# Quads of q and k loaded by kind in place of by half of the partitions, and the late constant rows sent ahead of the first shift

## The chip, the cores and the metric

The kernel runs on one core of one Trainium2 chip. The metric is the device time of one execution in microseconds; the kernel before was timed in three runs, of which the median counts. One execution was profiled. The engines are named as the profile names them: PE is TensorE (PEld its weight loads), DVE is VectorE, ACT is ScalarE, POOL is GpSimd, SP is SyncE, whose queue issues all transfers of this kernel.

## What is computed

A block of three parts on x of 2 x 512 x 512 in float32: half a gated feed-forward, an attention with 32 heads of 16, and the same half feed-forward again.

```
x = x + 0.5 * ffn(layernorm(x))
x = x + attn(layernorm(x))
x = x + 0.5 * ffn(layernorm(x))

attn: q, k, v = split(clip(x @ w_qkv.T, -8, 8))
      q, k = layernorm(q) * q_w + q_b, layernorm(k) * k_w + k_b      # over all 512 columns
      scores = q k^T / 4 + slope[head] * (key - query), keys after the query masked
      softmax(scores) @ v, then @ w_out.T
```

## The kernel before, in words

Products are made in three passes of float32 pieces (a high part, a low part, their cross products). The attention stands between the two feed-forwards and is what the change touches.

q and k come out of the projection by tiles of 128 tokens, are normalised, turned and split into high and low parts (`staged`). SP writes each tile to a scratch tensor in HBM (`stacks`) by `write_staged`, four copies of 256 KB to a tile, and loads from there the operands of the scores: a *quad* is what two groups of four heads need, 1.5 MB, and has one of four places in `ring`. A place holds, along the partitions, two heads' worth of contraction rows: rows 0 to 63 for e = 0, 64 to 127 for e = 1. Of each 64 rows 48 are parts of q (index 0 of the tile) or of k (index 1), which `load_quad` brings; four to six are constants for the position bias, which `load_constant` brings from `con_rows` once for each place; and two more on the q side, rows 52 and 53, are the shift, minus the row maximum in two parts.

The scores are made twice. `first_scores` (line 1238, with `mask_first`, line 1262) gives the maxima, which VectorE takes (lines 977 and 980) and splits (`shift`), TensorE turns (`turn_shift`, line 1295), ScalarE copies to `m_t` (line 744) and SP copies by `load_shift` (line 449, four copies of 4 KB) into the ring. `second_scores` (line 1248) has the shift in its contraction, so that ScalarE can take the exponentials (line 736) straight from it; `mask_second` (also line 1262) comes ahead of it, and waits for the group's shift at i = 0. Step s of the loop has the second scores of group s - 2 and the first scores of group s, in five units each (i = 0 to 4); so the shift of group G, turned in step G + 1, is needed at the start of step G + 2.

SP's order is written out by hand in `attention_loads`: the constants of places 0 and 1, the writes of the first batch's four tiles, quads 0 and 1, the writes of tile 4, and then for each step the shift, constants, half a quad and parts of a tile's writes. All of it goes into one queue, and SP waits in this order too. `first_scores` of a quad waits until all of that quad and its constants have landed (`quad_loaded`, one count for each place). What a step loads stands in tables; the first number of a pair is the quad, the second its half:

```
HALVES_AT = {1: ((2, 0),), 2: ((2, 1),), 3: ((3, 0),), 4: ((3, 1),), 6: ((4, 0), (4, 1)), 7: ((5, 0),), 8: ((5, 1),),
             9: ((6, 0),), 10: ((6, 1),), 11: ((7, 0),), 12: ((7, 1),)}
WRITES_AT = {1: ((5, (0, 1)),), 2: ((5, (2, 3)),), 3: ((6, (0, 1)),), 4: ((6, (2, 3)),), 5: ((7, range(4)),)}
```

In that loop s counts from 1 and its shift is that of group s - 1.

Of the kernel before, what the change touches and what calls it, by code (L numbers as in the profile page):

```python
# [24 lines left out]
F32 = mybir.dt.float32  # L25
# [7 lines left out]
HD = D // H  # L33
KC = D // P
TILES = B * S // P
# [18 lines left out]
RINGS = 4  # L54
ROWS = 64
# [65 lines left out]
STEPS = range(NG + 2)  # L121
WO_AT = {9: 0, 10: 1}
GU_AT = {14: 0, 15: 1}
LATE_CONSTANTS = {1: 2, 3: 3}
HALVES_AT = {1: ((2, 0),), 2: ((2, 1),), 3: ((3, 0),), 4: ((3, 1),), 6: ((4, 0), (4, 1)), 7: ((5, 0),), 8: ((5, 1),),
             9: ((6, 0),), 10: ((6, 1),), 11: ((7, 0),), 12: ((7, 1),)}
WRITES_AT = {1: ((5, (0, 1)),), 2: ((5, (2, 3)),), 3: ((6, (0, 1)),), 4: ((6, (2, 3)),), 5: ((7, range(4)),)}
# [38 lines left out]
def quad_of(G):  # L166

    return G // 2


def phys_of(Q):

    return Q % RINGS
# [7 lines left out]
def block_of(G, j):  # L181

    return 2 * (G % 2) + j
# [7 lines left out]
def build(nc, x_in, w_gu, w_down, w_qkv, w_out, ln_w, qk_norm, con, out):  # L191
    persistent = ExitStack()
    with persistent:
        def sem(name):
            return persistent.enter_context(nc.semaphore(name))
# [3 lines left out]
        def at(offset, name, shape, dt=F32):  # L199
            return nc.alloc_sbuf_tensor_at(name, shape, dt, offset=offset)  # L200
# [51 lines left out]
        ring = [at(offset, f"ring{p}", [P, 2, QT, KC, P], F32R) for p, offset in enumerate((88960, 105344, 163776, 180160))]  # L252
# [24 lines left out]
        stacks = nc.dram_tensor("stacks", (B, 2, 8, 2 * HD, KC * S), F32R, kind="Internal").ap()  # L277
# [35 lines left out]
        qk_done = sem("qk_done")  # L313
# [11 lines left out]
        quad_loaded = [sem(f"quad_loaded{p}") for p in range(RINGS)]  # L325
# [33 lines left out]
        def updates_before(f):  # L359

            return f * (FFN_UPDATES + ATT_UPDATES)
# [19 lines left out]
        def piece_source(p):  # L381
            kind, _, c = p
            if kind == "gu":
                return w_gu[c], PIECE
            if kind == "wd":
                return w_down[c], D
            return {"qk": w_qkv[c], "v": w_qkv[4 + c % 2], "wo": w_out[c % 2]}[kind], PIECE
# [16 lines left out]
        @block.sync  # L404
        def _(sp):
            def load_piece(n):

                sp.wait_ge(piece_lo, n - RAW + 1)
                source, size = piece_source(pieces[n])
                sp.dma_start(raw[:, n % RAW, 0:size], source).then_inc(raw_loaded[n % RAW], 16)  # L410

            def write_staged(t, parts=range(4)):

                b, s = t // QT, t % QT
                sp.wait_ge(z_staged, 2 * (t + 1))
                for kind in parts:
                    a, row = ((0, 0), (0, HD), (1, HD), (1, 0))[kind]
                    sp.dma_start(stacks[b, a, :, row:row + HD, 512 * s:512 * s + 512].bitcast(F32),
                                 staged[:, s, kind].rearrange("p k n -> p (k n)").bitcast(F32)).then_inc(written[s], 16)

            def load_constant(p, e):

                for a, n in ((0, 4), (1, CON_ROWS - 4)):
                    rows = slice(ROWS * e + 3 * HD, ROWS * e + 3 * HD + n)
                    sp.dma_start(ring[p][rows, a].rearrange("p t k n -> p (t k n)").bitcast(F32),
                                 con_rows[2 * p + e, 4 * a:4 * a + n].bitcast(F32)).then_inc(quad_loaded[p], 16)

            def load_quad(Q, e):

                b, i, p = Q // 4, Q % 4, phys_of(Q)  # L430
                if Q in (2, 3):
                    sp.wait_ge(qk_done, 2 * TILES)
                elif Q >= RINGS:
                    sp.wait_ge(b_filled, NU * (2 * (Q - RINGS) + 2))
                for s in range(QT):
                    sp.wait_ge(written[s], WRITES * (b + 1))
                for a, to, row, n in ((0, 0, 0, HD), (0, HD, 0, 2 * HD), (1, 0, 0, 2 * HD), (1, 2 * HD, HD, HD)):
                    rows = slice(ROWS * e + to, ROWS * e + to + n)
                    sp.dma_start(ring[p][rows, a].rearrange("p t k n -> p (t k n)").bitcast(F32),
                                 stacks[b, a, 2 * i + e, row:row + n].bitcast(F32)).then_inc(quad_loaded[p], 16)  # L440
            def load_shift(G):

                p = phys_of(quad_of(G))
                sp.wait_ge(m_taken, G + 1)
                for e in range(2):
                    rows = slice(ROWS * e + SCORED, ROWS * e + SHIFTED)
                    for j in range(2):
                        first = HD * e + 8 * j
                        sp.dma_start(ring[p][rows, 0, :, block_of(G, j), :].bitcast(F32),
                                     m_t[first:first + 8, G % 2, :].bitcast(F32)).then_inc(shift_loaded[G % 2], 16)  # L450

            def attention_loads():

                sp.wait_ge(x_updated, FFN_UPDATES)
                sp.wait_ge(con_saved, 16)
                for p in range(2):
                    load_constant(p, 0)
                    load_constant(p, 1)
                for t in range(QT):
                    write_staged(t)  # L460
                for Q in range(2):
                    for e in range(2):
                        load_quad(Q, e)
                write_staged(QT)
                for s in range(1, NG + 1):
                    load_shift(s - 1)
                    if s in LATE_CONSTANTS:
                        load_constant(LATE_CONSTANTS[s], 0)
                        load_constant(LATE_CONSTANTS[s], 1)
                    for Q, e in HALVES_AT.get(s, ()):  # L470
                        load_quad(Q, e)
                    for t, parts in WRITES_AT.get(s, ()):
                        write_staged(t, parts)
                    if s == 11:
                        load_piece(piece_no["gu", 1, 1])
                        load_piece(piece_no["wd", 1, 0])

            for t in range(TILES):
                sp.dma_start(x[:, t, :], x_in[t * P:(t + 1) * P, :]).then_inc(x_loaded[t], 16)
                if t == 0:  # L480
                    sp.dma_start(lnw_row[:, :], ln_w.broadcast_to([P, D])).then_inc(lnw_loaded, 16)
                if 1 <= t <= RAW:
                    source, n = piece_source(pieces[t - 1])
                    sp.dma_start(raw[:, t - 1, 0:n], source).then_inc(raw_loaded[t - 1], 16)
            sp.dma_start(con_rows.bitcast(F32), con).then_inc(con_saved, 16)
            sp.dma_start(wb[:, :, :], qk_norm).then_inc(wb_loaded, 16)
            for n, p in enumerate(pieces):
                if n < RAW or p == ("wd", 1, 0):
                    continue
                if p == ("gu", 1, 1):  # L490
                    attention_loads()
                else:
                    load_piece(n)
            base = updates_before(1) + TILES
            for t in range(TILES):

                sp.wait_ge(x_updated, base + t + 1)
                sp.dma_start(out[t * P:(t + 1) * P, :], x[:, t, :]).then_inc(stored, 16)
            sp.wait_ge(stored, 16 * TILES)
# [960 lines left out]
```

## Time and profile before

| | |
|---|---|
| timed runs | 760.82, 759.23, 757.16 us; median 759.23 |
| profiled execution | 756.44 us, of which the span of the instructions is 754.6 |
| PE busy | 721.9 us, 96% of the span |
| DVE, POOL, ACT busy | 308.1, 268.6, 221.8 us |
| mean granted clock | 0.993 |
| transfers | 53.93 MB, mean 71 GB/s |

The attention steps lie between about 318 and 505 us; the second feed-forward follows to the end. A time in a view counts from the start of the span. The profiled execution lies 0.1% below the fastest of the timed runs.

### The profile page before, as it was taken

Reading aid. Unit: us, or ns where it says so; the run is one execution under the profiler, and the core shown is the slowest. Engines: PE = TensorE matmul, PEld = TensorE weight load, DVE = VectorE, ACT = ScalarE, POOL = GpSimd, SP = SyncE. Lnnn points to the kernel's source line nnn. Section 1 sums busy time; section 2 is a strip of 40 time slices with the busy share of each in tenths; the row PEclk is TensorE's granted clock in tenths of the full one; section 3 lists DMA queues with packets and bytes.
Section 4 is the critical chain, followed back from the end, with each engine's and each line's share of the span. In section 5 each row is a group of like instructions: output and inputs, shape, how many; then the busy total and the mean of one; then the engine's idle time right before and its main releaser. Section 6 shows DMA issues by size and latency. Waiting matters only on the chain.

```text
span 754.6 us, 10821 instructions
## 1 busy us (share of the span) xinstructions
PE 721.9 (96%) x4346; PEld 547.3 (73%) x4346; DVE 308.1 (41%) x507; ACT 221.8 (29%) x360; POOL 268.6 (36%) x244
## 2 busy tenths in 40 slices
PE   3999999999999999997899999989999999999998
PEld 1788888888888888863455565567888888888886
DVE  6521211122135576475787876737222111212111
ACT  4412210021201156614555644664121200111200
POOL 4666640056447266600041010104654510266400
PEclk9999999999999999997999999999999999999999
DMA  7122110012112215856765450010312200031011
GB/s 258 43 83 83 56 58 15 1 64 62 59 61 104 74 29 163 165 119 125 142 141 97 101 114 2 8 39 1 100 54 84 70 14 1 1 111 43 1 56 56
DMA packets 19602, 53.93 MB, mean 71 GB/s; under 512 B 2944, under 2 KB 3456, under 8 KB 17920
## 3 DMA queue, kind: packets, MB, share of 16 engines
q1 hardware_dynamic: 19552, 53.23, 26.0%
q8 instruction: 35, 0.57, 0.3%
q14 instruction: 15, 0.12, 0.1%
HBM read 42.48 MB, written 11.14 MB: 71 GB/s over the span
## 4 chain that ended last, share of the span: by engine, by line
PE 86%; DVE 4%; DMA 3%; ACT 3%; issue 2%; SPq 1%; POOL 1%; ACTq 0%; DVEq 0%
PE ps L1073 23%; PE ps L1075 23%; PE ps L1074 23%; PE ps L1312 4%; DMA ring<-m_t 2%; PE ps L1262 2%; ACT probs L736 2%; PE ps L1238 2%; DVE row_max L980 2%; PE ps L1248 1%; PE ps L1349 1%; PE ps L1325 1%; PE ps L1356 1%; DMA x<-x_in 1%; PE ps L1350 1%
## 5 line engine op out<-in xcount | busy, mean ns | idle before, releaser
L1073 PE MATMUL ps<-xt_hi,gu_hi 128*128 128x512 f32 x448 | 177.3, 396 | 0.2 <-issue 0.2
L1075 PE MATMUL ps<-xt_lo,gu_hi 128*128 128x512 f32 x448 | 176.6, 394 | 0.0
L1074 PE MATMUL ps<-xt_hi,gu_lo 128*128 128x512 f32 x448 | 176.0, 393 | 0.0
L582 POOL TENSOR_TENSOR act_lo<-act_f,act_hi 128x512 fp32r<-128x512 f32 x56 | 72.6, 1296 | 182.3 <-ACT act_hi L684 181.6
L903 DVE TENSOR_TENSOR act_f<-ps,silu_g 128x512 f32<-128x512 f32 x56 | 38.8, 692 | 229.4 <-PE ps L1075 136.9
L674 ACT ACTIVATE silu_g<-ps 128x512 f32<-128x512 f32 x56 | 33.6, 599 | 304.9 <-PE ps L1075 304.9
L736 ACT ACTIVATE probs<-ps 128x1024 f32<-128x1024 f32 x80 | 80.4, 1024 | 65.9 <-PE ps L1248 65.9
L1073 PEld LDWEIGHTS ps<-xt_hi,gu_hi 128*128 128x128 f32 x448 | 84.2, 188 | 19.9 <-issue 1.3
L1074 PEld LDWEIGHTS ps<-xt_hi,gu_lo 128*128 128x128 f32 x448 | 84.2, 188 | 19.3
L1075 PEld LDWEIGHTS ps<-xt_lo,gu_hi 128*128 128x128 f32 x448 | 84.2, 188 | 19.2
L980 DVE TENSOR_REDUCE row_max<-ps 128x2 f32<-128x768 f32 (+1 forms) x96 | 79.1, 865 | 30.3 <-PE ps L1262 30.2
L1073 PE MATMUL ps<-wd_hi,act_hi 128*128 128x512 f32 x224 | 88.4, 395 | 0.0
L1075 PE MATMUL ps<-wd_lo,act_hi 128*128 128x512 f32 x224 | 88.0, 393 | 0.0
L1074 PE MATMUL ps<-wd_hi,act_lo 128*128 128x512 f32 x224 | 87.9, 392 | 0.0
L558 POOL TENSOR_TENSOR gu_lo<-raw,gu_hi 128x1024 fp32r<-128x1024 f32 x28 | 69.4, 2479 | 41.5 <-DVE gu_hi L863 39.0
L892 DVE SCALAR_TENSOR_TENSOR x<-ps,x 128x512 f32<-128x512 f32 x40 | 27.6, 691 | 126.8 <-PE ps L1075 118.3
L1075 PEld LDWEIGHTS ps<-wd_lo,act_hi 128*128 128x128 f32 x224 | 42.1, 188 | 9.6
L1074 PEld LDWEIGHTS ps<-wd_hi,act_lo 128*128 128x128 f32 x224 | 42.1, 188 | 9.4
L1073 PEld LDWEIGHTS ps<-wd_hi,act_hi 128*128 128x128 f32 x224 | 42.1, 188 | 9.3
L1312 PE MATMUL ps<-probs,vext 128*17 128x256 f32 (+3 forms) x512 | 45.5, 453 | 2.4 <-ACT probs L736 2.4
L1238 PE MATMUL ps<-ring 52*128 52x512 f32 (+3 forms) x256 | 37.1, 349 | 4.2 <-ACT probs L736 3.5
L558 POOL TENSOR_TENSOR wd_lo<-raw,wd_hi 128x512 fp32r<-128x512 f32 x28 | 36.4, 1303 | 8.9 <-ACT wd_hi L658 6.0
(105 smaller groups left out, 860.1 us busy)
## 6 DMA issues: line engine op xcount, KB each, us to landing
raw<-w_gu SPq DMA_DIRECT2D x28, 512.0 KB, 3.2
stacks<-staged SPq DMA_DIRECT2D x32, 256.0 KB
ring<-stacks SPq DMA_DIRECT2D x32, 256.0 KB
raw<-w_down SPq DMA_DIRECT2D x28, 256.0 KB, 2.6
ring<-stacks SPq DMA_DIRECT2D x32, 128.0 KB
raw<-w_qkv SPq DMA_DIRECT2D x6, 512.0 KB, 3.2
x<-x_in SPq DMA_DIRECT2D x8, 256.0 KB, 7.5
out<-x SPq DMA_DIRECT2D x8, 256.0 KB, 2.0
```

Source lines behind the costliest of these rows:

```text
L558: nc.gpsimd.tensor_tensor(lo, v, hi.bitcast(F32), ALU.subtract).then_inc(piece_lo, 1)
L582: nc.gpsimd.tensor_tensor(act_los[f][:, slot_of(c), at], act_fs[f][:, n % 2, :], act_his[f][:, slot_of(c), at].bitcast(F32), ALU.subtract) ...
L674: nc.scalar.activation(silu_gs[f][:, n % 2, :], ps[:, 2 * (n % 2), :], ACT.Silu).then_inc(silu_done, 1)
L736: nc.scalar.activation(probs[:, idx % PROBS, 0:2 * w].rearrange("p (e n) -> p e n", e=2), ps[:, bank:bank + 2, 0:w], ACT.Exp).then_inc(exp ...
L892: nc.vector.scalar_tensor_tensor(out=x[:, t, :], in0=ps[:, bank, :], scalar=scale, in1=x[:, t, :], op0=ALU.mult, op1=ALU.add).then_inc(x_u ...
L903: nc.vector.tensor_tensor(act_fs[f][:, n % 2, :], ps[:, 2 * (n % 2) + 1, :], silu_gs[f][:, n % 2, :], ALU.mult).then_inc(act_f_ready, 1)
L980: last = nc.vector.tensor_reduce(row_max[:, G % 2, :, j, qt], ps[:, bank:bank + 2, col:col + w], mybir.AxisListType.X, ALU.max)
L1073: nc.tensor.matmul(dst, w[0], v[0], start=first, stop=False)
L1074: nc.tensor.matmul(dst, w[1], v[0], start=False, stop=False)
L1075: return nc.tensor.matmul(dst, w[0], v[1], start=False, stop=last)
L1238: nc.tensor.matmul(ps[:, bank + e, col:col + w].rearrange("p (t n) -> p t n", n=P), ring[p][rows, 0, qt, block_of(G, j), :], ring[p][rows, ...
L1312: last = nc.tensor.matmul(ps[32 * s:32 * s + VW, PV, kc * P:S], vext[:, b, kc, head_of(G, e, j), :], probs[:, (NU * G + i) % PROBS, e * wi ...
```

## The change

`load_quad` loads a quad's q in one half and its k in the other; within a half the copies alternate between the two halves of the partitions (e = 0 and e = 1). Before, a half was all of e = 0 or all of e = 1, q first and then k. The copies themselves are the same eight to a quad, with the same sizes and the same count for the semaphore. The constants of places 2 and 3, loaded before in steps 1 and 3 behind a shift, are loaded ahead of the first shift, behind the writes of tile 4, and wait for the last q and k product, whose weights had that memory.

```diff
-LATE_CONSTANTS = {1: 2, 3: 3}
...
             def load_constant(p, e):
 
+                if p >= 2:
+                    sp.wait_ge(qk_done, 2 * TILES)
                 for a, n in ((0, 4), (1, CON_ROWS - 4)):
...
-            def load_quad(Q, e):
+            def load_quad(Q, a):
...
-                for a, to, row, n in ((0, 0, 0, HD), (0, HD, 0, 2 * HD), (1, 0, 0, 2 * HD), (1, 2 * HD, HD, HD)):
-                    rows = slice(ROWS * e + to, ROWS * e + to + n)
-                    sp.dma_start(ring[p][rows, a].rearrange("p t k n -> p (t k n)").bitcast(F32),
-                                 stacks[b, a, 2 * i + e, row:row + n].bitcast(F32)).then_inc(quad_loaded[p], 16)
+                for to, row, n in (((0, 0, HD), (HD, 0, 2 * HD)), ((0, 0, 2 * HD), (2 * HD, HD, HD)))[a]:
+                    for e in range(2):
+                        rows = slice(ROWS * e + to, ROWS * e + to + n)
+                        sp.dma_start(ring[p][rows, a].rearrange("p t k n -> p (t k n)").bitcast(F32),
+                                     stacks[b, a, 2 * i + e, row:row + n].bitcast(F32)).then_inc(quad_loaded[p], 16)
...
                 for Q in range(2):
-                    for e in range(2):
-                        load_quad(Q, e)
+                    for a in range(2):
+                        load_quad(Q, a)
                 write_staged(QT)
+                for p in range(2, RINGS):
+                    load_constant(p, 0)
+                    load_constant(p, 1)
                 for s in range(1, NG + 1):
                     load_shift(s - 1)
-                    if s in LATE_CONSTANTS:
-                        load_constant(LATE_CONSTANTS[s], 0)
-                        load_constant(LATE_CONSTANTS[s], 1)
-                    for Q, e in HALVES_AT.get(s, ()):
-                        load_quad(Q, e)
+                    for Q, a in HALVES_AT.get(s, ()):
+                        load_quad(Q, a)
```

On SP the stretch from tile 4's writes (`stacks<-staged`) to the second shift reads so before; `ring0` to `ring3` are the four places, `ring0_88<-m_t_98` is a shift of group 0 or 1, and a number of rows by 2048 columns is the shape of a copy:

```order
L418 DMA stacks<-staged_85 8x16x512 x3
L449 DMA ring0_88<-m_t_98 2x4x128 [waits m_taken]
L449 DMA ring0_88<-m_t_98 2x4x128 x3
L425 DMA ring2_90<-con_rows 4x2048
L425 DMA ring2_90<-con_rows 6x2048
L425 DMA ring2_90<-con_rows 4x2048
L425 DMA ring2_90<-con_rows 6x2048
L439 DMA ring2_90<-stacks 16x2048 [waits written2,written1,written3,written0,qk_done]
L439 DMA ring2_90<-stacks 32x2048 x2
L439 DMA ring2_90<-stacks 16x2048
```

And so of the change, from the same writes to the end of the first half quad:

```order
L417 DMA stacks<-staged_85 8x16x512 x3
L426 DMA ring2_90<-con_rows 4x2048 [waits qk_done]
L426 DMA ring2_90<-con_rows 6x2048
L426 DMA ring2_90<-con_rows 4x2048 [waits qk_done]
L426 DMA ring2_90<-con_rows 6x2048
L426 DMA ring3_91<-con_rows 4x2048 [waits qk_done]
L426 DMA ring3_91<-con_rows 6x2048
L426 DMA ring3_91<-con_rows 4x2048 [waits qk_done]
L426 DMA ring3_91<-con_rows 6x2048
L451 DMA ring0_88<-m_t_98 2x4x128 [waits m_taken]
L451 DMA ring0_88<-m_t_98 2x4x128 x3
L441 DMA ring2_90<-stacks 16x2048 [waits written2,written1,written3,written0,qk_done]
```

The constants of place 2 have moved from behind the first shift to ahead of it, those of place 3 with them from two steps later. The second place is step 3 before, with the shift of group 2 and what is queued behind it up to the shift of group 3:

```order
L449 DMA ring1_89<-m_t_98 2x4x128 [waits m_taken]
L449 DMA ring1_89<-m_t_98 2x4x128 x3
L425 DMA ring3_91<-con_rows 4x2048
L425 DMA ring3_91<-con_rows 6x2048
L425 DMA ring3_91<-con_rows 4x2048
L425 DMA ring3_91<-con_rows 6x2048
L439 DMA ring3_91<-stacks 16x2048 [waits written2,written1,written3,written0,qk_done]
L439 DMA ring3_91<-stacks 32x2048 x2
L439 DMA ring3_91<-stacks 16x2048
```

The same step of the change:

```order
L451 DMA ring1_89<-m_t_98 2x4x128 [waits m_taken]
L451 DMA ring1_89<-m_t_98 2x4x128 x3
L441 DMA ring3_91<-stacks 16x2048 [waits written2,written1,written3,written0,qk_done]
L441 DMA ring3_91<-stacks 16x2048
L441 DMA ring3_91<-stacks 32x2048 x2
```

The four constant copies are gone from it, and the half quad is now two copies of 16 rows, one for each half of the partitions, and then two of 32. No other engine's order differs.

## Rows read from the trace of the kernel before

**Rows 1.** The page: span, and the chain that ended last, by engine.

```profile
span 754.6 us, 10821 instructions
...
PE 86%; DVE 4%; DMA 3%; ACT 3%; issue 2%; SPq 1%; POOL 1%; ACTq 0%; DVEq 0%
```

**Rows 2.** Waits of all engines: us in total, times, longest us.

```profile
PEld ps L1262 <- DMA ring<-m_t: 7.0, 3, 3.0
...
PE ps L1262 <- DMA ring<-m_t: 6.1, 3, 2.8
```

**Rows 3.** The chain in order of time, attention steps: start us, us, what.

```profile
342.69 7.66 DMA ring<-m_t
...
366.92 5.51 DMA ring<-m_t
...
394.94 5.59 DMA ring<-m_t
```

**Rows 4.** Timeline of SP's issues, merged: start us, us, line, what, count.

```profile
255.81 2.65 SPq L425 DMA_DIRECT2D ring<-con_rows  x8
...
313.46 2.44 SPq L418 DMA_DIRECT2D stacks<-staged  x4
332.07 2.67 SPq L449 DMA_DIRECT2D ring<-m_t  x4
334.79 1.44 SPq L425 DMA_DIRECT2D ring<-con_rows  x4
336.41 1.69 SPq L439 DMA_DIRECT2D ring<-stacks  x4
338.14 1.29 SPq L418 DMA_DIRECT2D stacks<-staged  x2
340.65 2.64 SPq L449 DMA_DIRECT2D ring<-m_t  x4
```

**Rows 5.** Timeline of PE: first use of quad 0, and group 0's mask.

```profile
318.51 0.39 PE L1075 MATMUL ps<-v_lo,xt_hi 128*128 128x512 f32 x1
318.82 0.50 PE L1238 MATMUL ps<-ring 52*128 52x512 f32 x2
...
336.63 0.26 PE L1262 MATMUL ps<-before_half,ident_half 64*128 64x64 bf16 x4
```

**Rows 6.** Stretches from mask to mask: us, busy us by engine, PEclk, DMA share, GB/s.

```profile
336.60:347.60 11.00, 8.85 (x98) 4.75 (x97) 8.70 (x13) 5.16 (x6) 0.00 (x0) 0.84 0.92 162
347.60:350.40 2.80, 0.04 (x5) 0.01 (x2) 0.67 (x3) 0.00 (x0) 0.00 (x0) 1.00 0.73 118
350.40:361.70 11.30, 11.05 (x111) 5.63 (x111) 5.93 (x9) 5.86 (x7) 0.00 (x0) 0.70 0.42 97
361.70:370.30 8.60, 8.36 (x113) 4.61 (x109) 6.97 (x12) 5.52 (x7) 0.00 (x0) 1.00 0.83 151
370.30:372.50 2.20, 0.03 (x3) 0.02 (x4) 1.12 (x3) 0.00 (x0) 0.00 (x0) 1.00 1.21 193
372.50:381.10 8.60, 8.30 (x111) 4.85 (x113) 5.94 (x9) 5.48 (x7) 0.00 (x0) 1.00 0.38 91
```

**Rows 7.** Stretches of constants alone, and of tile 4's writes and just behind.

```profile
257.00:263.00 6.00, 6.00 (x32) 5.00 (x31) 2.25 (x6) 1.20 (x2) 0.94 (x2) 1.00 0.26 52
...
325.00:331.00 6.00, 6.00 (x42) 4.21 (x40) 4.07 (x8) 0.00 (x0) 0.00 (x0) 1.00 0.48 173
331.00:332.00 1.00, 0.87 (x9) 0.66 (x8) 0.97 (x4) 0.22 (x1) 0.00 (x0) 1.00 0.02 6
```

**Rows 8.** Stretches of the loads of quads 0 and 1, last column GB/s.

```profile
306.00:310.00 4.00, 4.00 (x24) 3.34 (x23) 3.08 (x5) 2.14 (x5) 2.99 (x4) 1.00 0.93 197
310.00:313.00 3.00, 3.00 (x17) 2.47 (x16) 1.46 (x3) 2.19 (x6) 2.10 (x3) 1.00 0.98 131
313.00:315.00 2.00, 2.00 (x10) 1.65 (x9) 0.20 (x1) 1.97 (x5) 0.72 (x1) 1.00 1.04 197
315.00:318.00 3.00, 3.00 (x16) 2.47 (x16) 0.69 (x1) 1.91 (x6) 1.29 (x1) 1.00 0.99 137
```

## The prediction

> **What bounds the kernel now.** The busy table and the chain that ended last come first: TensorE holds 86% of the chain [rows 1], so only what stops TensorE, or lowers its clock, counts. The list of waits is next, and of it the entries whose releaser is a transfer that the change moves. One kind is there: the mask matmul that opens the second scores of a group waits for the shift rows, `ring<-m_t`, three times, 6.1 us together, the longest 2.8 us [rows 2]. The chain puts them at the shifts of groups 1, 3 and 6: after the last of the four copies was issued the landing took another 7.66, 5.51 and 5.59 us [rows 3]. That is far more than it has to be. Shift 0 was issued from 332.07 at 0.67 us a copy, its last copy therefore near 334.1, and TensorE used it at 336.63 without a wait [rows 4, 5]: 2.5 us at most.
>
> The stretch table prices the waits [rows 6]. A step in the attention takes 8.6 us at full clock (361.7 to 370.3, and 372.5 to 381.1). TensorE stood still for 2.8 us before group 1's shift, and the next step then ran at a mean granted clock of 0.70 (so partly at 1.2 in place of 2.4 GHz) and took 11.3 us. The stop of 2.2 us before group 3's shift left the clock at 1.00. So group 1's late shift costs 2.8 us and 2.7 us of clock, group 3's 2.2 us, group 6's the rest of the 6.1, 1.1 us.
>
> Why they are late: all copies of this stretch go through SP's one queue, and what was issued ahead goes ahead. Ahead of shift 1 stand four constant copies, half a quad and two staged writes, issued from 334.79 to 339.4 [rows 4]. Ahead of shift 3 stands the same; ahead of shift 6 stands a whole quad and no constants. Shifts 2 and 4 have half a quad and two writes ahead of them and nobody waits for them: the late ones of groups 1 and 3 differ from them by the constants. Those are small but slow: eight of them alone, issued from 255.81, kept the queue in traffic until 263, at 52 GB/s, where quads move at 131 to 197 GB/s [rows 4, 7, 8]. I put the eight at 6.3 us, from the first traffic shortly before 257.
>
> **The change, part by part.** *Constants out of the steps.* Four copies leave the queue ahead of shift 1 and four ahead of shift 3, about 3 us of transfer each, and 1.44 us of issue ahead of the half quad [rows 4]. What is left ahead of each is half a quad (768 KB; the pattern of fast and slow stretches comes back every 5 us, I take 4.9) and two writes (512 KB at 173 GB/s, 3.0 us) [rows 7, 8]: 7.9 us, under a step of 8.6. Both waits should go.
>
> *Constants ahead of shift 0.* SP issues them behind the writes of tile 4, which end at 315.9 [rows 4]. The eight issues (2.65 us) delay nothing, since SP stands until 332.07 for the first shift anyhow, and the new wait on the q and k products is met: TensorE is at the v products by 318.82 [rows 5]. The transfers are another matter. The queue is full of quads until 325 and of tile 4's writes until just past 331 (share 0.48, then 0.02) [rows 7]; the empty queue behind them is the only cover, and shift 0 is issued at 332.07. The constants take 331.3 to 337.6, and shift 0 lies behind them. It lands between 337.6 (nothing more) and 340.1 (2.5 us more, the whole of an undisturbed landing); I take 339.1. TensorE wants it at 336.63: a new wait of 2.5 us, bounds 1.0 and 3.5. Behind that matmul on TensorE stand the second scores, the next group's first scores and the turn that yields shift 1; ScalarE's exponentials and VectorE's maxima wait for them.
>
> How long the step lasts after that wait: 8.6 us if the clock holds, 11.3 if it falls as after the 2.8 us stop. The step is 11.0 us long today at 0.84, with TensorE busy for 8.85 of it [rows 6]; the idle part is mostly VectorE in arrears, which catches up in the new wait. The new stop is nearer to 2.8 than to 2.2 us, so I expect a lower clock, and take 10.5. Group 1's mask matmul then starts at 339.1 + 10.5 = 349.6 in place of 350.4: **-0.8 us** (bounds 337.6 + 8.6 = 346.2 and 340.1 + 11.3 = 351.4, that is -4.2 and +1.0). Its shift is there: today it is issued 4.0 us into the step (336.63 to 340.65), so now at 343.1, done at 345.7, landed by 348.2; the queue, 337.6 + 7.9 = 345.5, is clear by then.
>
> *The step after.* With no stop ahead of it, it takes 8.6 in place of 11.3 us: **-2.7 us** (0 if the clock falls all the same). *Group 3's wait:* **-2.2 us**. *A shorter step with the same queue:* 7.9 us of transfers a step leave 0.7 us, and shifts 3 and 4 may be late by 0 to 1 us: **+0.5 us**.
>
> *Order of the quad copies.* The same eight copies with the same bytes, q of both halves and then k of both. Nobody reads a quad before all of it has landed, so the split by kind is worth nothing by itself. Whether copies on the two halves of the partitions run beside each other, the half quads loaded from 306 on show: the rate falls from 197 to 131 GB/s just where the last copy on one half meets the first one on the other (310 to 313, and again 5 us later, 137 from 315 to 318) and recovers to 197 inside a half [rows 8]. Neighbours on opposite halves did not help each other, so I take **0**. The upper end is a doubled rate, below. The first quad has cover: TensorE reached its first scores at 318.82 straight from the v products [rows 5].
>
> The Trainium skill, SBUF — State Buffer, under "Door 1: The DMA port swizzle", gives the two halves of the partitions different ports, for which this change would double the rate; the same page, under "Can I just issue two DMAs to hit both halves?", says no: it measured 6% for two such transfers and calls them serialized. The trace's dip agrees with the second. By 6% the 19 us of quads would end 1.1 us earlier, the new wait would shrink by that, and the sum would be -6.3 us.
>
> **Sum.** -0.8 - 2.7 - 2.2 + 0.5 = **-5.2 us**. The profiled execution took 756.44 us (span 754.6 [rows 1]), so 751.2. The timed runs lie higher, 757.16 to 760.82; from their median of 759.23 it is **754.0 us**. From the attention to the end TensorE stays the chain, so what is gained there is kept.
>
> **Rivals.** *The halves do run together.* The quads of 306 to 325 end up to 9.5 us earlier, and the constants are through before shift 0. No new wait; the waits of groups 1, 3 and 6 go, and the low clock behind the first: -2.8 - 2.7 - 2.2 - 1.1 = -8.8, 750.4 us. Some 3 us off those 19 are enough. For it: partitions 0 to 47 and 64 to 111 share nothing that the trace shows. Against it: the dips. 0.15.
>
> *The waits come back elsewhere.* The queue carries the same bytes, and every step is shorter; with the late end of group 1's start (+1.0), the low clock avoided (-2.7) and group 3's wait gone but shifts 3 and 4 late by 0.7 us each (-2.2 + 1.4), it is -2.5, 756.7 us, which cannot be told from no change: a measurement of this kernel tells 0.5%, 3.8 us. For it: only 0.7 us of room in a step. 0.22.
>
> *Shift 0 much later: slower.* From 335 on the constants run beside the half quad issued behind them, where today's eight ran alone. If the eight take twice as long (12.6 us), the shift lands at 345.4, the step runs at 11.3 and group 1 starts at 356.7: +6.3 - 2.7 - 2.2 + 0.5 = +1.9, 761.1 us. It decides from a landing at 344.3 on (339.1 + 5.2). For it: shift 1 took 7.66 us behind four constants [rows 3]. Against it: the eight alone were through in 6.3. 0.13.
>
> **How the numbers follow.** The forecast has 0.5; of it four fifths lie beyond 3.8 us. Faster: 0.4 + 0.15 = 0.55. Slower by over 0.5%: a good half of the last rival, 0.08. The rest, 0.37, is no change. The range runs from 749.0 (just past the first rival's 750.4) to 760.2 (the +1.0 of a late first shift with nothing gained back); the forecast alone, by its bounds, 750.2 to 757.
>
> **What would show it.** In the list of waits, `ring<-m_t` with a new wait near 336.6 of 1 to 3.5 us, none near 348 or 370, and the one of group 6 at 1.1 us as before. Eight constant copies issued from about 316, and light traffic from 331 to 338. A granted clock of 1.00 in the step after group 1's shift. The quads of 306 to 325 as long as now, with the dips moved. Wrong it would be if the quads end early, if no wait shows near 336.6, or if the clock is low for two steps behind that wait.

## Result: 746.4 us, and the profile after

| | before | after |
|---|---|---|
| median of the timed runs | 759.32 us (756.61 to 761.26, 6 runs) | 746.36 us (745.82 to 748.12, 6 runs) |
| profiled execution | 756.44 us, span 754.6 | 746.41 us, span 744.6 |
| mean granted clock in it | 0.993 | 1.0 |

The ratio is 0.9837, 95% interval 0.9812 to 0.9862: 1.6% faster, 13.0 us by the medians where 5.2 were forecast, and below the range of 749.0 to 760.2. Profile against profile it is 10.0 us. The other 3.0 have no one place: the profiled execution of before lay at the quick end of its runs, which the part on the base of the forecast takes up. Two executions lie far outside all others, the profiled one of e9 below (1170.7 us at a granted clock of 0.563) and one of before beside it (2447.83 us), and the ratios leave them out.

The page of after, span and chain by engine. The transfers, 3% of the chain in [rows 1], are down to 1%:

```profile
span 744.6 us, 10821 instructions
...
PE 90%; DVE 4%; ACT 2%; DMA 1%; issue 1%; POOL 1%; SPq 0%; DVEq 0%; ACTq 0%
```

The waits of after (us in total, times, longest). Lines have moved by two: 1264 is the mask, 1240 the first scores, 1250 the second. Of the three waits of [rows 2] one is left:

```profile
PEld ps L1264 <- DMA ring<-m_t: 0.7, 1, 0.7
PE ps L1264 <- DMA ring<-m_t: 0.4, 1, 0.4
```

The chain of after has one landing of a shift, the one of group 6, where [rows 3] has three:

```profile
386.12 4.37 DMA ring<-m_t
```

SP's timeline of after. The constants are issued at once behind tile 4's writes, as expected, and the step has no constants between the shift and the half quad [rows 4]:

```profile
314.24 2.43 SPq L417 DMA_DIRECT2D stacks<-staged  x4
316.72 4.16 SPq L426 DMA_DIRECT2D ring<-con_rows  x8
332.71 2.70 SPq L451 DMA_DIRECT2D ring<-m_t  x4
335.59 1.70 SPq L441 DMA_DIRECT2D ring<-stacks  x4
337.33 1.30 SPq L417 DMA_DIRECT2D stacks<-staged  x2
341.28 2.65 SPq L451 DMA_DIRECT2D ring<-m_t  x4
```

TensorE's timeline of after at group 0's mask. A wait would stand in brackets behind the row; there is none, where the forecast had 2.5 us [rows 5]:

```profile
336.65 0.60 PE L1083 MATMUL ps<-ident_bf 128*128 128x512 bf16 x2
337.26 0.26 PE L1264 MATMUL ps<-before_half,ident_half 64*128 64x64 bf16 x4
...
338.45 0.49 PE L1240 MATMUL ps<-ring 52*128 52x512 f32 x2 [0.65 <-DVE row_max L982]
...
341.50 0.34 PE L1264 MATMUL ps<-before_half,ident_half 64*128 64x128 bf16 x4 [0.81 <-DVE row_max L982]
```

Stretches of after (us, busy us by engine, granted clock, DMA share, GB/s): the steps from mask to mask as in [rows 6], then the constants and the quads as in [rows 7, 8].

```profile
337.20:346.70 9.50, 7.35 (x98) 4.15 (x97) 8.65 (x13) 5.16 (x6) 0.00 (x0) 1.00 0.64 155
346.70:355.30 8.60, 8.32 (x115) 4.63 (x110) 6.66 (x12) 5.45 (x7) 0.00 (x0) 1.00 0.65 157
355.30:363.90 8.60, 8.35 (x117) 4.68 (x115) 6.98 (x12) 5.52 (x7) 0.00 (x0) 1.00 0.60 167
381.00:390.50 9.50, 8.16 (x113) 4.58 (x109) 8.06 (x12) 5.53 (x7) 7.73 (x5) 1.00 0.82 163
...
329.00:335.00 6.00, 5.88 (x34) 4.17 (x32) 4.26 (x6) 1.55 (x2) 0.00 (x0) 1.00 0.28 61
...
310.00:313.00 3.00, 3.00 (x16) 2.42 (x15) 1.60 (x2) 2.14 (x5) 2.16 (x2) 1.00 1.03 232
313.00:315.00 2.00, 2.00 (x12) 1.70 (x11) 0.69 (x1) 1.42 (x4) 1.29 (x1) 1.00 1.11 193
315.00:318.00 3.00, 3.00 (x17) 2.46 (x16) 0.69 (x1) 1.92 (x6) 1.28 (x1) 1.00 1.01 134
...
307.00:323.00 16.00, 16.00 (x81) 12.49 (x80) 6.96 (x10) 8.55 (x20) 8.01 (x8) 1.00 1.01 197
```

The 10.0 us of the spans come apart by the starts of the groups' masks, before against after:

| stretch | before | after | difference |
|---|---|---|---|
| start of group 0's mask | 336.63 | 337.26 | +0.63 |
| to group 1's | 13.77 (2.76 of it the wait) | 9.49 | -4.28 |
| to group 2's | 11.29 | 8.55 | -2.74 |
| to group 3's | 10.79 (wait 2.17) | 8.56 | -2.23 |
| to group 6's (from 5's) | 10.92 (wait 1.21) | 9.56 (wait 0.37) | -1.36 |

Together -9.98; all other steps are alike to 0.05 us. Of the second row 1.3 us are this execution's luck: the same kernel profiled again (e12 below) also has no wait at group 0, but its step from there to group 1's mask ran at a granted clock of 0.84 (336.6 to 347.4) and took 10.82 us, by its timeline of TensorE:

```profile
336.59 0.26 PE L1264 MATMUL ps<-before_half,ident_half 64*128 64x64 bf16 x4
...
347.41 0.26 PE L1264 MATMUL ps<-before_half,ident_half 64*128 64x64 bf16 x4
```

That execution's span is 745.7 us, 8.9 under before's.

The quads move at 197 GB/s from 307 to 323. The same stretch of the kernel before, in the same columns:

```profile
307.00:323.00 16.00, 16.00 (x86) 12.48 (x84) 6.96 (x10) 8.50 (x20) 7.51 (x7) 1.00 1.03 169
```

By the packets in the trace, the 384 packets of 8 KB of quads 0 and 1 take 17.0 us from the first start to the last end where they took 19.5, at a mean of 0.66 us for one in place of 0.77. Of one profile this rate should not be read too finely: the six that issue the two quads in the new order (after, and e2, e7, e8, e11 and e12 below) show 183 to 197 GB/s.

### The profile page after: what moved, and what is told of

Same layout as the page of the kernel before. It is cut to its first block, busy times and chain, and to the rows that moved or that the text cites. A ratio compares the mean times of both kernels' runs of the same rounds, so it can differ in the third digit from the quotient of the medians.

```text
span 744.6 us, 10821 instructions
## 1 busy us (share of the span) xinstructions
PE 718.3 (96%) x4346; PEld 546.2 (73%) x4346; DVE 309.0 (42%) x507; ACT 221.4 (30%) x360; POOL 268.7 (36%) x244
## 4 chain that ended last, share of the span: by engine, by line
PE 90%; DVE 4%; ACT 2%; DMA 1%; issue 1%; POOL 1%; SPq 0%; DVEq 0%; ACTq 0%
PE ps L1075 24%; PE ps L1077 24%; PE ps L1076 24%; PE ps L1314 4%; PE ps L1264 3%; PE ps L1240 2%; ACT probs L738 2%; DVE row_max L982 2%; PE ps L1250 2%; PE ps L1095 1%; PE ps L1327 1%; PE ps L1351 1%; PE ps L1352 1%; PE ps L1358 1%; PE ps L1164 1%
## 5 line engine op out<-in xcount | busy, mean ns | idle before, releaser
L1314 PE MATMUL ps<-probs,vext 128*17 128x256 f32 (+3 forms) x512 | 43.7, 437 | 2.4 <-ACT probs L738 2.4
```

The costliest lines, as they stand in the source:

```text
L1314: last = nc.tensor.matmul(ps[32 * s:32 * s + VW, PV, kc * P:S], vext[:, b, kc, head_of(G, e, j), :], probs[:, (NU * G + i) % PROBS, e * wi ...
```

## The experiments

All kernels were timed in five rounds. In the table "quads" is the rate from 307 to 323, and the columns of groups give the wait of the mask matmul for its shift in the profiled execution.

| kernel | us (range) | ratio, 95% interval | quads GB/s | gr. 0 | gr. 1 | gr. 3 | gr. 6 |
|---|---|---|---|---|---|---|---|
| before | 758.63 (754.55 to 761.69) | 1 | 169 | 0 | 2.76 | 2.17 | 1.21 |
| e1 constants alone | 748.50 (746.27 to 749.82) | 0.9864, 0.9838 to 0.9890 | 173 | 0.51 | 0 | 0 | 0.93 |
| e2 order alone | 751.02 (749.29 to 757.40) | 0.9909, 0.9874 to 0.9944 | 195 | 0 | 0 | 1.1 | 0 |
| e3 by kind, not alternating | 748.15 (746.31 to 749.66) | 0.9860, 0.9831 to 0.9889 | 180 | 1.66 | 0 | 0 | 0.57 |
| e4 place 2's constants alone | 756.47 (753.32 to 758.56) | 0.9969, 0.9951 to 0.9988 | 162 | 0.28 | 0 | 3.6 | 0 |
| e5 halves and sizes alternate | 747.59 (745.46 to 749.00) | 0.9849, 0.9825 to 0.9873 | 188 | 1.23 | 0 | 0 | 0.28 |
| e6 sizes paired, one half | 752.79 (751.68 to 754.77) | 0.9919, 0.9893 to 0.9945 | 164 | 2.65 | 0 | 0 | 1.78 |
| e7 constants twice | 748.65 (745.98 to 751.16) | 0.9864, 0.9838 to 0.9890 | 191 | 0 | 0 | 0 | 0.41 |
| e8 quad 4 in two steps | 761.60 (759.23 to 765.26) | 1.0043, 1.0021 to 1.0064 | 183 | 0 | 0 | 0 | 0 |
| e10 e1 with gaps filled | 752.09 (746.22 to 755.25) | 0.9887, 0.9850 to 0.9924 | 172 | 0.33 | 0 | 0 | 1.02 |
| e11 e2 with gaps filled | 751.62 (750.79 to 752.82) | 0.9905, 0.9868 to 0.9941 | 188 | 0 | 2.26 | 2.0 | 0.23 |
| e12 the change again | 747.50 (747.28 to 750.01) | 0.9855, 0.9817 to 0.9892 | 190 | 0 | 0 | 0 | 0.28 |

The range of before is that of 17 runs beside e1 to e4; beside e5 to e8 the median was 758.05, beside the last ones 759.64, and the ratios are to those. e9 stands apart, below.

**The two halves of the change.** e1 takes the constants alone, on the order of before:

```diff
             def load_constant(p, e):
+                if p >= 2:
+                    sp.wait_ge(qk_done, 2 * TILES)
...
                 write_staged(QT)
+                for p in range(2, RINGS):
+                    load_constant(p, 0)
+                    load_constant(p, 1)
...
-                    if s in LATE_CONSTANTS:
-                        load_constant(LATE_CONSTANTS[s], 0)
-                        load_constant(LATE_CONSTANTS[s], 1)
```

> The constants of places 2 and 3 ahead of the first shift, the quads in the old order (all of one half of the partitions, then all of the other). Theory A, both parts are needed: the quads of 306 to 325 take 19 us as before, the constants run from 331 to 337 and shift 0 comes late; a wait of TensorE for shift 0 of 1 to 2.5 us near 337, no wait at groups 1 and 3, the one of group 6 at 1.2 us as before; ratio to before 0.988 to 0.994. Theory B, the constants alone did it: no wait at group 0, ratio 0.984 as the whole change.

e2 takes the order of the copies alone, with the constants in steps 1 and 3:

```diff
-            def load_quad(Q, e):
+            def load_quad(Q, a):
...
-                for a, to, row, n in ((0, 0, 0, HD), (0, HD, 0, 2 * HD), (1, 0, 0, 2 * HD), (1, 2 * HD, HD, HD)):
+                for to, row, n in (((0, 0, HD), (HD, 0, 2 * HD)), ((0, 0, 2 * HD), (2 * HD, HD, HD)))[a]:
+                    for e in range(2):
...
```

> The quads by kind and alternating, the constants of places 2 and 3 behind the shifts in steps 1 and 3 as before. Theory A, the order makes the quads faster: those of 306 to 325 take 17 us in place of 19; the wait at group 6 falls from 1.2 to 0.4 us; the waits at groups 1 and 3 are shorter by 0.5 to 1 us each, but there; ratio 0.990 to 0.998. Theory B, the order gives nothing: all three waits as before, ratio 0.998 to 1.002.

Each half is worth most of the whole: by the medians -10.1 us and -7.6, the whole change -13.0. They do not add up because both take the same things away: the step behind group 1's mask is 2.73 us shorter in either profile (8.56 for 11.29), and both shorten the way to group 1 (by 3.24 us in e1 and 1.89 in e2) and to group 3 (2.24 and 1.06). In e1 the waits of groups 1 and 3 are gone, and the forecast's new wait is there, but short; its ratio lies between the two theories. TensorE's timeline of e1, group 0's mask:

```profile
337.53 0.26 PE L1264 MATMUL ps<-before_half,ident_half 64*128 64x64 bf16 x4 [0.51 <-DMA ring<-m_t]
```

The step behind it took 10.5 us, as forecast, at a clock of 0.84, by the stretches of e1:

```profile
337.50:348.00 10.50, 8.85 (x97) 4.64 (x97) 8.10 (x13) 5.16 (x6) 0.00 (x0) 0.84 0.73 158
```

In e2 the wait of group 1's mask matmul is gone as well (its weight load still waited 0.28 us), although the four constants stand ahead of its shift as before. That looked like a gain of the order, but the step ahead of it (to 348.8) had become slower, at a clock of 0.71, by the stretches of e2:

```profile
336.90:348.80 11.90, 9.99 (x98) 5.79 (x97) 8.70 (x13) 5.27 (x6) 0.00 (x0) 0.71 0.87 179
```

Whether the shift was in time, or the step late, e11 decides.

**By kind, but not alternating.** e3 is the whole change with the two loops of `load_quad` exchanged, so that the copies of one half of the partitions follow each other within a kind:

```diff
-                for to, row, n in (((0, 0, HD), (HD, 0, 2 * HD)), ((0, 0, 2 * HD), (2 * HD, HD, HD)))[a]:
-                    for e in range(2):
+                for e in range(2):
+                    for to, row, n in (((0, 0, HD), (HD, 0, 2 * HD)), ((0, 0, 2 * HD), (2 * HD, HD, HD)))[a]:
```

> The whole change, but the copies of a kind don't alternate: 16 and 32 rows of one half of the partitions, then 16 and 32 of the other. Theory A, alternating from copy to copy is what makes the quads faster: they take about 19 us from 306, a wait at group 0 of 1 to 2.5 us, ratio as of the constants alone, 0.988 to 0.994. Theory C, it is enough that q and k come apart, so that each half quad has both halves of the partitions: 17 to 18 us, no wait at group 0, ratio 0.984.

Neither theory came whole: 180 GB/s lies between the two orders, the time is that of e1, and group 0's mask waits 1.66 us, by TensorE's timeline of e3:

```profile
338.36 0.26 PE L1264 MATMUL ps<-before_half,ident_half 64*128 64x64 bf16 x4 [1.66 <-DMA ring<-m_t]
```

**Constants of one place.** e4 is before with place 2's constants ahead of the first shift and place 3's left in step 3:

```diff
...
+                for p in range(2, 3):
+                    load_constant(p, 0)
+                    load_constant(p, 1)
...
-                    if s in LATE_CONSTANTS:
-                        load_constant(LATE_CONSTANTS[s], 0)
-                        load_constant(LATE_CONSTANTS[s], 1)
+                    if s == 3:
+                        load_constant(3, 0)
+                        load_constant(3, 1)
```

> The old order of the quads; only the constants of place 2 ahead of the first shift, those of place 3 in step 3 as before. Theory A: four constants take 3 us in the queue, which is over at 334 to 335, so shift 0 is used at most 0.5 us late; no wait at group 1 and no low clock behind it, the wait at group 3 stays at 2.2 us; ratio 0.990. Theory B, any constants ahead of shift 0 are covered: no wait at group 0, ratio 0.987, that is the whole change less 2.2 us.

The ratio of 0.9969 missed both branches. Group 1's wait went and group 3's grew from 2.17 to 3.6 us; the step behind it then ran at a mean clock of 0.60, by the stretches of e4:

```profile
368.80:381.30 12.50, 12.39 (x109) 6.64 (x109) 5.77 (x9) 5.96 (x7) 0.00 (x0) 0.60 0.36 101
```

So what place 2's constants gave was given back two steps later. At group 2's mask e4's profile is 5.1 us ahead of before's; the step to group 3's mask with its longer wait takes 1.4 us more than in before, the one behind it 3.9 us more (12.50 for 8.60), and group 4's mask starts at 381.31 where it did at 381.08. A step that is shorter reaches the next late shift earlier.

**Halves or sizes.** The change alternates halves, and it also puts copies of one size next to each other. e5 keeps the halves alternating and mixes the sizes; e6, on e1, pairs the sizes and does not alternate:

```diff
# e5
...
+                parts = (((0, 0, HD), (HD, 0, 2 * HD)), ((2 * HD, HD, HD), (0, 0, 2 * HD)))[a]
+                for e, (to, row, n) in zip((0, 1, 0, 1), (*parts, *reversed(parts))):
...
# e6, against e1
-                for a, to, row, n in ((0, 0, 0, HD), (0, HD, 0, 2 * HD), (1, 0, 0, 2 * HD), (1, 2 * HD, HD, HD)):
+                for a, to, row, n in ((0, 0, 0, HD), (1, 2 * HD, HD, HD), (0, HD, 0, 2 * HD), (1, 0, 0, 2 * HD)):
```

> The whole change, but within a kind the copies are 16 rows on one half of the partitions, 32 on the other, 32 on the first, 16 on the other, so that neighbours differ in half and mostly in size (after: 16, 16, 32, 32 with alternating halves). Theory H (copies on opposite halves run partly beside each other, the sizes don't matter): the quads from about 306 take 17 us as in the change, no wait for the shift of group 0, 746 us (745 to 748.5). Theory S (it is neighbours of one size that run well, and the change happened to pair them): 18 to 19 us, a wait of 0.5 to 1.7 us before group 0's mask as with e1_constants_only and e3_by_kind_in_a_row, 748.5 us.

> The constants ahead of the first shift, the quads still loaded half by half of the partitions as before, but each half in the order of sizes of the change: 16, 16, 32, 32 rows. Theory H: neighbours on one half of the partitions do not help each other, the quads take 19 us as in e1_constants_only, group 0's mask waits 0.5 us for its shift, 748.5 us. Theory S: 17 us, no wait there, 746.5 us.

188 and 164 GB/s: it is the halves. In the table the kernels fall apart by that alone: 162 to 173 GB/s without alternating (before, e1, e4, e6, e10), 183 to 197 with it (after, e2, e5, e7, e8, e11, e12), and e3 between.

The packets show where the gain lies. Take the 384 packets 16 at a time in the order of their start, so that a copy of 16 rows is one set and one of 32 rows two. From the third set on, the set behind a 16-row copy is the slow one in all these kernels (one set of e7 apart), at a mean of 0.88 to 1.08 us a packet, whether the half changes there or not. The other sets took 0.67 to 0.71 us where neighbours lie mostly on one half, 0.63 in e3 and 0.57 to 0.59 where the halves alternate. e5 has the sizes in the order of before and is slow in the same places (sets 7 and 8 at 0.98 and 1.00 us, for 1.12 and 1.02), and only its other sets are faster. So the dips of [rows 8] belong to 16-row copies, and the order of the halves decides the pace between them. Whether that is the half that is written or the block of `stacks` that is read stays open: e picks both, and no run tells them apart.

Not all came as that theory had it: e5 still waited 1.23 us for shift 0, although its constants were through by 335.3, nearly as early as in after (335.1). e6 waited 2.65, about the forecast's own figure, and took 752.8 us where 748.5 was expected; TensorE's timeline of e6:

```profile
339.38 0.26 PE L1264 MATMUL ps<-before_half,ident_half 64*128 64x64 bf16 x4 [2.65 <-DMA ring<-m_t]
```

**The constants twice.** e7 is the change with the eight copies issued once more, into rows that nobody reads, ahead of the first shift:

```diff
...
+            def load_constant_again(p, e):
+                first = ROWS * e + SHIFTED
+                for a, n in ((0, 4), (1, CON_ROWS - 4)):
+                    sp.dma_start(ring[p][first + 4 * a:first + 4 * a + n, a].rearrange("p t k n -> p (t k n)").bitcast(F32),
+                                 con_rows[2 * p + e, 4 * a:4 * a + n].bitcast(F32)).then_inc(con_twice, 16)
...
                     load_constant(p, 1)
+                    load_constant_again(p, 0)
+                    load_constant_again(p, 1)
...
```

> The whole change, and the eight constant copies once more behind themselves, ahead of the first shift, into rows that nobody reads. This measures what a queue of constants ahead of the shift costs when the cover is gone. In the change the constants' traffic ended near 335 and shift 0 landed at 336.5, 0.8 us before its use at 337.3. If the constants cost in the queue what they took there (about 5.5 us for eight): the shift lands near 342, group 0's mask waits 4 to 5 us, the step behind it runs at a lower clock for part of its length, 746.4 + 4.5 + 1 = 752 us (750 to 754). If a short copy overtakes them (the price was never in the queue): no wait over 1 us and 747 us.

No wait at all for shift 0; what is left of waits for a shift is again one of 0.4 us at group 6. The stretch that holds 61 GB/s in after, in e7:

```profile
329.00:335.00 6.00, 5.87 (x36) 4.08 (x35) 4.03 (x7) 1.55 (x2) 0.00 (x0) 1.00 0.27 91
```

Half as many bytes again went through in the same time at the same share of the engines. By the packets, the 80 of e7 took 0.39 us each and lasted from 328.1 to 335.7, the 40 of after 0.61 us and from 329.1 to 335.1. Twice the constants took 7.6 us in place of 6.1, so the theory that the price doubles with the copies fell. The 748.65 us fit the expectation's other branch (747) only roughly; the step behind group 0's mask ran at 0.85 in the profile, with no late shift to blame.

**Quad 4 in two steps.** e8 tried to remove the last wait, 0.4 us, by taking the whole quad out of step 6:

```diff
-HALVES_AT = {1: ((2, 0),), 2: ((2, 1),), 3: ((3, 0),), 4: ((3, 1),), 6: ((4, 0), (4, 1)), 7: ((5, 0),), 8: ((5, 1),),
-             9: ((6, 0),), 10: ((6, 1),), 11: ((7, 0),), 12: ((7, 1),)}
+HALVES_AT = {1: ((2, 0),), 2: ((2, 1),), 3: ((3, 0),), 4: ((3, 1),), 6: ((4, 0),), 7: ((4, 1),), 8: ((5, 0),), 9: ((5, 1),),
+             10: ((6, 0),), 11: ((6, 1),), 12: ((7, 0),), 13: ((7, 1),)}
```

> The whole change, with quad 4 loaded half in step 6 and half in step 7, and quads 5 to 7 each one step later, so that no shift has a whole quad ahead of it. If the last wait for a shift (0.4 us before group 6's mask, in a step of 9.56 us where the others take 8.55) comes from the whole quad ahead of that shift: no wait for a shift is left, group 6's step is 8.6 us, 745.3 us. If something else holds that step (the maxima or the exponentials), the wait moves and the time stays at 746.4 us. Either is within what the time alone can tell, so the waits and the mask times decide.

Neither branch came: the wait for the shift went and a worse one took its place. Group 8's first scores stand in the same step as group 6's second, and the quad's second half, issued behind the shift of that very step, lands 3 us after the step has begun. TensorE's timeline of e8:

```profile
389.26 0.26 PE L1264 MATMUL ps<-before_half,ident_half 64*128 64x64 bf16 x4
...
392.30 0.50 PE L1240 MATMUL ps<-ring 52*128 52x512 f32 x2 [2.49 <-DMA ring<-stacks]
```

The same happens at the next two quads, as the waits of e8 add up (us in total, times, longest):

```profile
PE ps L1240 <- DMA ring<-stacks: 8.1, 3, 3.1
```

e8's profile is 14.2 us longer than after's; 8.1 of that are these waits, and its mean granted clock is 0.989. A whole quad ahead of shift 6 at 0.4 us is the cheaper of the two.

**The gaps filled.** Seven matmuls of 128x512 into a bank that nobody reads then, in the idle time of the step behind group 0's mask; the same edit on the change (e9), on e1 (e10) and on e2 (e11), and the unaltered change on the same chip (e12):

```diff
...
+            def fill(n):
+                for _ in range(n):
+                    nc.tensor.matmul(ps[:, TB, :], ident_bf[:, :],
+                                     ident_bf[:, :].unsqueeze(1).broadcast_to([P, 4, P]), start=True, stop=True)
...
+                    if (s, i) == (2, 0):
+                        pe.wait_ge(m_taken, 1)
+                        fill(2)
                     if s < NG:
                         first_scores(s, i)
                         mask_first(s, i)
+                    if s == 2 and i < 2:
+                        fill(2 + i)
```

> The whole change, and seven matmuls of 128x512 whose result nobody reads, put into the idle time of TensorE in the step behind group 0's mask (two ahead of group 2's first scores, two behind them, three ahead of the turn of shift 1). Theory C (what is left of the spread between executions, and between this change and its parts, is a low clock in that step, brought on by 1.9 us of waits for the maxima in it): granted clock 1.00 in that step in every run, spans 743.6 to 745, median 746.0 and a narrower spread than 745.8 to 748.1. Theory N (the clock doesn't depend on those gaps): the same spread and median as the change, 746.4, or some tenths more, since seven matmuls of 0.22 us fill gaps that are there anyhow.

> The constants ahead of the first shift with the old order of the quads (as e1_constants_only, 748.5 us, five of its six executions at a clock under 1.0), and the same seven matmuls. Theory C: clock 1.00 in the step behind group 0's mask, 746.5 us; the wait of 0.5 us for shift 0 and the one of group 6 stay. Theory N: 748.5 us.

> The new order of the quads with the constants left in steps 1 and 3 (as e2_order_only, 751.0 us, 11.9 us for the step behind group 0's mask at a clock of 0.71), and the same seven matmuls. Theory C: that step takes 9.5 us at 1.00, and then shift 1, which landed at 348.8, is late for it by some 2 us: the wait before group 1's mask comes back, and the time stays near 751 us (749.5 to 752). Theory N: step 2 is as long as it was, no wait there, 751 us. The list of waits tells them apart, not the time.

> The changed kernel once more, unaltered, on the chip of e9_change_filled, so that the two can be set side by side: 746.4 us (745.8 to 748.1), granted clock 0.995 to 1.0.

e11 settles e2. At a clock of 1.00 the step takes 9.6 us, and then TensorE stands for shift 1, which lands near 348.5 as it did in e2. The stretches of e11:

```profile
336.70:346.30 9.60, 9.00 (x105) 4.60 (x104) 8.75 (x13) 5.28 (x6) 0.00 (x0) 1.00 0.86 174
346.30:348.50 2.20, 0.01 (x2) 0.00 (x0) 0.64 (x3) 0.00 (x0) 0.00 (x0) 1.00 0.98 208
```

and its timeline of TensorE at the end of them:

```profile
348.56 0.33 PE L1270 MATMUL ps<-before_half,ident_half 64*128 64x64 bf16 x4 [2.26 <-DMA ring<-m_t]
```

So the order alone brings shift 1 in some 1.6 us earlier (350.4 to 348.8), which is not enough; the constants in that step have to go for the wait to go. In e2 the low clock had only hidden it.

e9's profile says nothing of the edit. Its ratio is 0.9837, 0.9796 to 0.9879, against e12's 0.9855: no difference that the time can tell. Its other five executions took 745.16 to 748.52 us, granted clock 0.997 to 1.0, where e12's six had 0.995 to 0.998 and 747.28 to 750.01 us, a little above the change's first six. e10 came out against theory C in its time: four executions at a clock of 1.0 and 746.2 to 748.8 us, but five at 0.991 to 0.995 and 752.1 to 755.3, longer than any of e1 without the filling. In the profiles of e10 and e11 the filled step did run at 1.00, but so it did in after and e8 without filling, so that the filling holds the clock there is not shown. Where it fell in those five no profile shows.

## Why the prediction was wrong

Two terms of the sum failed, the order at 0 and the wait for shift 0 at 2.5 us, and so did the base from which the gain was taken. By the profiles, where 5.2 us were forecast, e1 with the old order is 7.6 us under before, the change 10.0 and the change again (e12) 8.9. So 2.4 us of the miss are there without the new order: 1.6 in the start of group 0's mask (0.9 later than before, not 2.5), 0.5 in the step put as shorter, 0.3 at group 6. The order on top of that is worth 1.3 to 2.4 us in the profiles, which the times alone don't tell (the intervals of e1 and of the change overlap). Another 3 us are the base.

**The order of the quad copies, put at 0.** e2, the order alone, gained 7.6 us by the medians and 7.1 in its profile. The step that failed is the reading of the dip where one half follows the other [rows 8] as "neighbours on opposite halves did not help each other". What meets there are two 16-row copies, and the set behind one of those is slow in every order; nothing in [rows 8] shows neighbours of 32 rows on opposite halves. The dip agreed with serialized transfers only by that confusion. In after a dip stands where four 16-row copies meet, at the end of quad 0 and the start of quad 1 (134 GB/s from 315 to 318), the copies before it reach 232 GB/s, and the stretch as a whole runs at 197 in place of 169. The two quads and tile 4's writes end earlier, the constants begin at 329.1 where e1's begin at 330.4, and shift 0 lands at 336.5, 0.8 us ahead of its use. Group 6's wait, which has a whole quad ahead of it, is 0.84 us shorter. The rival "the halves do run together" named what happened: no new wait, groups 1 and 3 free, and -8.8 us of profile time against -10.0 and -8.9; its condition, some 3 us off those 19, was nearly met by 2.5. The Trainium skill, SBUF — State Buffer, under "Can I just issue two DMAs to hit both halves?", has 6% and speaks of two transfers as serialized. Here, for two orders of sixteen copies in one queue, the alternating kernels move 8 to 17% more than before from 307 to 323, and the measurement decides.

**The constants ahead of shift 0, put at 2.5 us of new wait (1.0 to 3.5).** Mis-sized for the old order, and wrong for the new. Kernels whose quads do not alternate waited 0.51, 0.33 and 2.65 us (e1, e10, e6), e3 1.66; those that alternate 0, 0, 0 and 0 (after, e7, e8, e12) and 1.23 (e5). The constants did last about as long as put (6.1 us in e1, by the packets, for 6.3), and then the shift landed at 337.5 and not at 339.1: the traffic began 0.9 us earlier, while the last writes still drained, and the landing took 1.0 us more in place of 1.5. What sets that last part stays open: behind the last constant packet the landing took 1.4 us in after and 2.6 to 2.8 in e3, e5 and e6, so the earlier end of the quads is not all that decides on the wait. The rival "shift 0 much later" needed 12.6 us for the eight; they took 5.5 to 6.8 in all kernels that have them there, and sixteen took 7.6 in e7.

**Group 1's start, -0.8 us, was -3.65.** There was no wait, and the step lasted 9.49 us at 1.00 and not 10.5. The second is luck: in e12, the same kernel, it took 10.82 us at 0.84, and the term comes to -2.99. The forecast's length was right, 10.53 us in e1 and 10.19 in e6, whose group 1 starts at 349.57, where 349.6 was written; its reason, a low clock after a stop near 2.8 us, cannot be the whole of it, since e7 and e12 ran at 0.85 and 0.84 there without any stop for the shift.

**The step after, -2.7, and group 3's wait, -2.2,** were right: -2.74 and -2.23 in after, and the same in e1 (8.56 and 8.55 us). e4 and e11 show the reason given, the four constants queued ahead of shifts 1 and 3: where they stay, the wait stays.

**The shorter step with the same queue, +0.5,** was 0. Nobody waits for shifts 2 to 4.

**Group 6's wait "at 1.1 us as before"** went to 0.37. That is -1.36 us with what hung on it (-0.93 in e12), and no term of the sum had it.

**The bounds.** By its own terms the forecast alone reached up to 759.0 and not 757, since "0 if the clock falls all the same" was left out of the upper end (+1.0 + 0 - 2.2 + 1.0). It does not bear on the miss, which is at the lower end.

**The base.** The forecast took a gain reckoned in one execution off the median of others. Of the 17 runs of before beside e1 to e4, those at a mean granted clock of 0.993 took 754.55 and 756.57 us, those at 0.984 took 759.8 to 761.69; the profiled one was at 0.993. So low clock took more in most other executions; no profile of those shows where. Of the low stretches in [rows 6] the one at 0.70 follows the wait for shift 1, which the change takes away, and the twelve executions of the change (six of after, six of e12), at 0.995 to 1.0, spread over 745.8 to 750.0 us. That the median gained 3 us more than the profile for this reason is argued from the mean clocks, not shown.

What brings the low clock in the step behind group 0's mask stays open. TensorE's waits for the maxima there are the same in after, e2, e7 and e12 (0.8, 0.6 to 0.7 and 0.4 us), at granted clocks of 1.00, 0.71, 0.85 and 0.84, and after and e12 are one kernel.

## What to carry to other kernels

A dip in a transfer rate at the border of two copies does not say what another order would do: two things can change at one border (here the half, and that two small copies meet), so compare the rate over the whole load between two orders, in which only one of them differs. Where late rows in a queue make an engine wait, ask which copies ahead of them could go into a stretch in which the queue is idle, and move all of them, since a shorter step uncovers the next one (e4). And take a gain from the profile off the profiled execution's time, and then ask at what clock the other executions ran: the median can gain more than the profile shows, and a single step of one profile can be 1.3 us of luck.

## What the runs showed of the hardware beyond that

Sixteen copies of 16 or 32 rows of 8 KB in one queue moved at 162 to 173 GB/s with neighbours mostly on one half of the partitions and at 183 to 197 with neighbours on opposite halves (and with the block that is read changing along), in two orders of their sizes each. The 16 packets behind a 16-row copy took 0.88 to 1.08 us each in either case; the others took 0.67 to 0.71 us on one half and 0.57 to 0.59 alternating. Copies of 4 and 6 rows left room beside them: 40 packets of 8 KB at a mean of 0.61 us lasted 6.1 us, and 80 at 0.39 lasted 7.6. And a step that was shortened in one place can hide a wait in the next by running at a lower clock: e2's matmuls had no wait at group 1, and e11's had 2.26 us there as soon as the step ran at 1.00.
